# Two runs of weighted values per round of an attention pipeline, instead of five

**Trace summary.** The page is one execution under the profiler, slowest core; times in us unless marked ns, Lnnn a source line. Parts: engine busy times, 40 slices in busy tenths (PEclk is TensorE's granted clock), DMA queues, the critical chain, the costliest instruction groups (busy, mean ns, idle before and its releaser), DMA issues.

```text
span 326.7 us, 7016 instructions; the slowest of 8 cores (323.1 to 326.7 us)
## 1 busy us (share of the span) xinstructions
PE 285.7 (87%) x2240; PEld 196.2 (60%) x2240; DVE 179.9 (55%) x512; ACT 184.4 (56%) x581; POOL 123.2 (38%) x318
## 2 busy tenths in 40 slices
PE   0187688899999999999899889999999999999995
PEld 0043344456555655566455578779777787777673
DVE  4413555466766666667664343332566656655773
ACT  8033345565666665566567521333877777777771
POOL 3563311354566555664553369003232033033000
PEclk9999879999999999999999979999999999999999
DMA  5804642455544333334430000000000000000000
GB/s 152 249 5 102 142 103 54 112 120 127 124 103 96 69 71 69 70 73 94 91 69 6 2 0 6 2 0 2 2 2 9 3 13 10 3 11 12 0 13 23
DMA packets 28005, 18.10 MB, mean 55 GB/s; under 512 B 2912, under 2 KB 26336, under 8 KB 27968
## 3 DMA queue, kind: packets, MB, share of 16 engines
q1 hardware_dynamic: 27968, 17.64, 23.7%
HBM read 6.16 MB, written 0.66 MB: 21 GB/s over the span
## 4 chain that ended last, share of the span: by engine, by line
PE 64%; POOL 10%; DVE 9%; issue 6%; DMA 5%; SPq 3%; ACT 1%; POOLq 0%; DVEq 0%; ACTq 0%
PE bank L1423 5%; PE bank L1420 5%; PE bank L719 5%; PE bank L1436 4%; PE bank L681 4%; PE bank L692 4%; PE bank L1022 3%; DVE negmax_a L562 3%; PE bank L1473 3%; DMA X<-in_x 3%; PE bank L708 3%; PE bank L656 3%; POOL h_a L231 2%; POOL xg_a L226 2%; PE bank L1395 2%
## 5 line engine op out<-in xcount | busy, mean ns | idle before, releaser
L562 DVE TENSOR_REDUCE negmax_a<-bank 128x4 f32<-128x512 f32 (+1 forms) x80 | 53.4, 670 | 27.8 <-PE bank L692 27.0
L495 ACT ACTIVATE pT_a<-bank 128x512 f32<-128x512 f32 (+1 forms) x80 | 47.8, 599 | 25.1 <-PE bank L708 25.1
L1208 ACT ACTIVATE p_l<-bank,negmax_l 128x116 f32<-128x116 f32 (+1 forms) x128 | 44.7, 355 | 7.7 <-DVE negmax_l L1274 6.4
L487 ACT ACTIVATE turned_a<-bank 128x512 fp32r<-128x512 f32 (+1 forms) x48 | 24.9, 529 | 40.3 <-PE bank L681 40.3
L1274 DVE TENSOR_REDUCE negmax_l<-bank 96x2 f32<-96x256 f32 (+1 forms) x64 | 26.2, 410 | 28.4 <-PE bank L1420 15.4
L692 PE MATMUL bank<-kB_a,turned_a 128*128 128x512 f32 x80 | 40.1, 508 | 0.9 <-DVE negmax_a L562 0.9
L719 PE MATMUL bank<-pT_a,vpad_a 128*32 128x128 f32 (+1 forms) x640 | 33.9, 285 | 0.0
L708 PE MATMUL bank<-qB_a,turned_a 128*128 128x512 f32 (+1 forms) x80 | 29.6, 402 | 0.9 <-DMA qB_a<-mT_a 0.9
L719 PEld LDWEIGHTS bank<-pT_a,vpad_a 128*32 128x32 f32 (+1 forms) x640 | 12.6, 108 | 21.0 <-issue 17.9
L1208 ACT ACTIVATION_READ_ACCUMULATOR p_l<-bank,negmax_l 128x1 f32 (+1 forms) x128 | 25.1, 196 | 0.0
L1155 POOL COPY xpad_l<-X 128x160 f32<-128x160 f32 x8 | 2.6, 322 | 53.2 <-PE bank L1473 53.2
(11 more groups left out here) (181 smaller groups left out, 663.1 us busy)
## 6 DMA issues: line engine op xcount, KB each, us to landing
kB_a<-turned_a SPq DMA_DIRECT2D x64, 80.0 KB, 2.2
qB_a<-turned_a SPq DMA_DIRECT2D x64, 80.0 KB, 2.2
last_pack_sb<-in_last_pack SPq DMA_DIRECT2D x4, 340.0 KB, 3.6
ff_pack_sb<-in_ff_pack SPq DMA_DIRECT2D x4, 320.0 KB, 3.2
VEC<-in_vectors SPq DMA_DIRECT2D x1, 640.0 KB, 11.2
out<-yt_l SPq DMA_DIRECT2D x8, 80.0 KB, 1.6
qB_a<-mT_a SPq DMA_DIRECT2D x32, 10.0 KB
self_pack_sb<-in_self_pack SPq DMA_DIRECT2D x1, 480.0 KB, 6.8
```

Of the source, the lines that this page charges most:

```text
L487: act.activation(blocks.turned[:, j % T_BUFS, a:b, :], bank[:, 0:128 * (b - a)].rearrange("p (g n) -> p g n", n=N), ACT.Copy).then_inc(tur ...
L495: act.activation(pT[0:keys(j), n % RING, :], T[n % 2][0:keys(j), :], ACT.Exp, scale=scale).then_inc(p_ready, 1)
L562: dve.tensor_reduce(negmax[:, j % 2, 4 * g:4 * g + 4], src, AX.X, ALU.max, negate=True).then_inc(s_reduced, 1)
L1208: last = act.activation(p[0:rows, u, c, at:at + cols], S[c % 2][0:rows, at:at + cols], ACT.Exp, bias=negmax[0:rows, m:m + 1], accum_out=su ...
```

**Old kernel.**

| what | value |
|---|---|
| median of 3 runs | 329.08 us (328.76 to 344.66) |
| profiled execution's own time | 328.42 us |
| its span on the slowest core | 326.7 us |
| PE busy | 285.7 us, 87% |
| DVE busy | 179.9 us, 55% |
| ACT busy | 184.4 us, 56% |
| POOL busy | 123.2 us, 38% |
| L719 (`weighted`) PE | x640, 33.9 us, 285 ns each |
| PE share of the chain that ended last | 64%; POOL 10%, DVE 9%, issue 6% |

**Reference program.**

```python
q = (x @ wq).reshape(b, n, heads, dh).transpose(0, 2, 1, 3)
...
sim = jnp.einsum('bhid,bhjd->bhij', q, k) * scale
a = jax.nn.softmax(sim, axis=-1)
out = jnp.einsum('bhij,bhjd->bhid', a, v)
out = out.transpose(0, 2, 1, 3).reshape(b, n, heads * dh)
return out @ wo + bo
```

**Change tried.** Only TensorE's order in a round changes. Groups 3 and 4 of `weighted` are done in one run near the start of the following round, groups 0, 1 and 2 in one run ahead of `project`. `turn_num` stands two matmuls later, and part 2 of `turn_stack` directly after part 1. No instruction is added or left out.

```diff
             at(scores_turned, i - 1, 0)
             at(scores_turned, i - 1, 1)
+            at(weighted, i - 2, 3)
             at(weighted, i - 2, 4)
             midway(pe, i, 0)
             at(turn_stack, i + 3, 0)
             at(turn_max, i)
-            at(turn_num, i - 2)
             at(scores, i + 1, 0)
             at(scores_turned, i - 1, 2)
+            at(turn_num, i - 2)
             at(project_out, i - 3)
             if i >= 0:
                 at(turn_h, i + 4)
             midway(pe, i, 1)
-            at(weighted, i - 1, 0)
             at(scores, i + 1, 1)
             at(scores_turned, i - 1, 3)
             at(turn_stack, i + 3, 1)
+            at(turn_stack, i + 3, 2)
+            at(weighted, i - 1, 0)
             at(weighted, i - 1, 1)
-            at(turn_stack, i + 3, 2)
+            at(weighted, i - 1, 2)
             for j in projected(i):
                 if i < 0:
                     at(turn_h, j)
                 at(project, j)
             midway(pe, i, 2)
             at(scores, i + 1, 2)
             at(scores_turned, i - 1, 4)
-            at(weighted, i - 1, 2)
             at(turn_a, i - 2)
             at(scores, i + 1, 3)
-            at(weighted, i - 1, 3)
             at(scores, i + 1, 4)
             midway(pe, i, 3)
```

**Forecast.** It took a loop through TensorE, VectorE's maxima and GpSimd's split and norm to bound full rounds; 2.3 us there plus 2.5 us in the last rounds, together about 5 us saved, gave 324.2 us, range 319.5 to 327.5.

**Effect.** New time over old: 0.9881, so faster.

The changed kernel takes 325.22 us (median of 4 runs, 324.77 to 325.56). The kernel before took 328.76, 329.08 and 329.95 us; a fourth run of 344.66 us was in the slower state that this program falls into now and then, and is left out. The ratio is 0.9881, 95% interval 0.9859 to 0.9903, so 3.9 us less.

A forecast was written before the change was run, and what follows sets the result against it.

The forecast's parts named there:

- mechanism of the full rounds: In full rounds a loop sets the pace: turn_h, TensorE to third scores matmul, VectorE's maxima, GpSimd's split and norm.
- two terms: About 2.3 us saved over 11 full rounds, and another 2.5 us in the five or six last rounds.
- TensorE saves 0.7 us a round, but doesn't set the pace: Three runs fewer save TensorE about 0.7 us per 9.16 us round, but it already waits 0.27 and 0.23 us.
- VectorE can use only the 0.21 us that it idled before the maxima of group 3: Between third and last scores matmul, each full round gains only VectorE's idle 0.21 us; 2.3 us over 11 rounds.
- The last rounds, without norm and projection, give 0.3 to 0.6 us each, another 2.5 us: In the five or six last rounds, a gain of 0.3 to 0.6 us each, another 2.5 us.
- The feared way to be slower: turn_num's half-microsecond delay makes turn_stack part 2 wait over 0.3 us a round through VectorE: about 331 us.

**Why the prediction was right.**

The prediction said 324.2 us (319.5 to 327.5), and 325.22 was measured. Its mechanism of the full rounds held. That the sum came out so near is in part luck: one of its two terms was too small by half, the other had the wrong sign.

**The main cause.** The time fell because weighted group 2 no longer stands between the third and the fourth scores matmul of a round. There it held back VectorE's maxima of group 3, in a loop through VectorE and GpSimd's layer norm back to TensorE, and this loop set the pace of the full rounds. Three runs show it by the length of a full round of the cross attentions (from one `turn_h` to the next, 9.08 us before, 8.67 with the whole change). With groups 0 to 2 merged alone it takes 8.67 to 8.69 us. With group 3 merged with 4 alone it stays at 9.08. With groups 2 to 4 moved to the next round but all five runs kept apart it falls to 8.83, with not one switch of TensorE saved; there TensorE has no wait left in the round, so the remaining 0.16 us needs the merged runs. From round 0 to round 12 the change gives 4.5 us in the mean over the cores.

**"TensorE saves 0.7 us a round, but doesn't set the pace"**: right that it doesn't set the pace; the saving came out smaller. Without TensorE's two waits for GpSimd (0.50 us in all before, 0.54 after) a round went from 9.16 - 0.50 = 8.66 us to 8.78 - 0.54 = 8.24, so 0.42 us, and its busy time over the span from 285.7 to 277.5 us. The Trainium skill, TensorEngine Tiling (Array Packing), Key Properties, says that changing the tiling mode drains TensorE. The trace agrees as far as it goes: one group costs 0.42 us of busy time, three in one run 0.86. That a drain is what the switch costs, no run here shows. With one run saved at a place outside the loop (group 3 merged with 4 alone) the round did not fall at all: the waits for the split maxima grew from 4.0 to 7.6 us instead.

**"VectorE can use only the 0.21 us that it idled before the maxima of group 3"**: the right place, but too small by half. From the maxima of group 2 to those of group 3 the round lost 0.30 us (1.18 to 0.88), because without a wait VectorE starts an instruction before the record of the one ahead ends (the maxima of group 3 started at 90.46 us, the instruction ahead of them at 90.19 for 0.35). Another 0.07 us came between `turn_h` and the third scores matmul (3.13 to 3.06), where the prediction had called two single runs and one of three groups equal. Together that is 0.37 us; the round fell by 0.38 there and by 0.41 in the cross rounds, instead of 0.21, and the full rounds gave 4.5 us instead of 2.3.

**"The last rounds, without norm and projection, give 0.3 to 0.6 us each, another 2.5 us"**: wrong, and in sign. The prediction named no wait or path for this term. Rounds 12 to 15 took 0.89 us more than before, and only 0.24 came back behind them. TensorE now came to the shifted scores before their maxima had landed, and waited up to 1.60 us for them on the slowest core, 2.05 on another.

SyncE's queue issues them behind four key-block transfers: VectorE had copied the maxima of one round by 153.27 us, and they were issued at 155.90, right behind the keys. Keys (2.63 us), maxima (1.61) and queries (2.65) follow each other with hardly a gap, 7.1 us in all, and a round here took 7.0 to 7.4 us before. The Trainium skill, Perfetto Trace Analysis, What "DMA-bound" means, names an issuing sequencer that is solid with DMA slices as one of the things that bind; the trace agrees for this stretch, 6.9 us of issuing in the 7.1 from 153.16 to 160.26.

With the key blocks of the last two attentions left out, the whole took 323.40 us with the change, and the three rounds took 20.31 us in place of 22.55 with the change and 20.89 in place of 21.66 without it. So these transfers cost 0.77 us before the change and 2.24 after, and 1.5 us of the gain was given back there. Without them the change gains 0.58 us in three rounds, 0.2 each, so the term was too large even so. The lower clock after the waits (0.50 to 0.81 in a stretch of 3 us on seven of the eight cores, 1.00 on all before) is part of the 2.24 us; it was not run by itself, but the one core without it took 22.06 us, and the others 22.6 in the mean.

It isn't the shorter full rounds that make the last ones longer: with groups 0 to 2 merged alone the full rounds are as short, and the three last ones took 20.85 to 20.98 us on the five cores whose clock stayed at 1.00 in them. So the moves that gave the full rounds nothing, group 3 to group 4 and the later `turn_num`, are what the last rounds pay for; which of the two stays open.

**The feared way to be slower**, that the later turning of the sums (`turn_num`) delays VectorE's division and its copies of h: it did not bind with the change, since with groups 0 to 2 merged and the turning at its old place the cross round is no shorter (8.67 to 8.69 us). But it was close. With GpSimd's norm 0.61 us shorter the cross round fell only from 8.67 to 8.60 us, and TensorE then waited 0.17 us for just these copies. That the later turning is the reason is read from the order of the trace; it was not run by itself.

**What to carry to other kernels.**

In a software pipeline ask of every move not how much work it saves the busiest engine, but whether the matmul that another engine is waiting for comes earlier; here a switch saved at one place was worth nothing, and a mere move at another, with no switch saved, was worth 0.25 us a round. Price the stages with another mix of work by themselves, with a named wait for each, and look at the queue with the least slack there: here SyncE's issue order took back 1.5 us in the last rounds. A move that gains nothing in the full rounds is not free for that. When one loop is shortened, look for the next one close behind it before pricing the step.

**What the runs showed of the hardware.**

A short recorded wait can cost more than its own length: 0.21 us of idle time on VectorE was worth 0.30, since instructions that do not wait overlap by some 0.08 us in the records.

A wait in the middle of dense matmul work was followed, in some cases, by the lower clock level, and its length alone doesn't tell in which. After waits of 1.33 and then 1.60 us on one core, the clock stayed at 1.00 after the first (two matmuls in 0.70 us) and was 0.50 for about 3 us after the second. On another core of the same execution waits of 1.46 and 1.70 us left it at 1.00.

With groups 0 to 2 merged alone, all eight cores waited 0.9 and then 0.8 us for GpSimd in the same round. Seven of them took 10.24 to 10.29 us for the round (on the slowest core the clock was 0.50 from 62 to 64 us); the eighth, whose clock stayed at 1.00, took 8.69. So the lower clock cost about 1.6 us there, about as much as the two waits before it.
